# Stack rows ordered by dimension with the four heads side by side, and fewer stack and shift transfers

### What is the reference?

```python
qkv = sn_dense(batch, W_qkv, u_qkv, sigma_qkv)
q, k, v = jnp.split(qkv, 3, axis=-1)
split_heads = lambda t: t.reshape(b, n, h, hd).transpose(0, 2, 1, 3)
q, k, v = (split_heads(q), split_heads(k), split_heads(v))
att = jnp.einsum('bhqd,bhkd->bhqk', q, k) * hd ** (-0.5)
att = jnp.where(causal[None, None] == 0, big_neg, att)
att = jax.nn.softmax(att, axis=-1)
x = jnp.einsum('bhqk,bhkd->bhqd', att, v)
x = sn_dense(x.transpose(0, 2, 1, 3).reshape(b, n, d), W_proj, u_proj, sigma_proj)
x = layernorm(batch + x)
x = layernorm(x + fp8(x / input_scale) * input_scale @ (weight * weight_scale) + bias)
```

### Which lines change?

The columns of the q and k weights are reordered within a group from head by head to dimension by dimension, so that in the scratch the rows of the four heads for one dimension lie together, 8 KB in one piece, where they were four rows of 2 KB, each 16 rows apart. A stack row then is one such piece. Each group's stacks are filled by six loads in place of twelve: three k loads of 48, 32 and 16 partitions, and three q loads that repeat one part over as many partitions. The four shift transfers a half (three rows of one head each) become three (one row of four heads each).

```diff
-                            W["qk"][:, c, :, part * GD:(part + 1) * GD],
-                            qkv_raw[:, c, part * D:(part + 1) * D].rearrange("p (g d) -> p g d", g=NG),
+                            W["qk"][:, c, :, part * GD:(part + 1) * GD].rearrange("p g (d h) -> p g d h", h=HG),
+                            qkv_raw[:, c, part * D:(part + 1) * D].rearrange("p (g h d) -> p g d h", g=NG, h=HG),
                             coef[:, 0:1], None, ALU.mult)
...
     buf = (NG * b + g) % STACKS
-    for r in range(len(Q_PARTS)):
-        rows = slice(r * HD, (r + 1) * HD)
-        for stack, part, first in ((T["k_stack"], K_PARTS[r], GD), (T["q_stack"], Q_PARTS[r], 0)):
-            src = S["qk"][bass.ds(b, 1), g, part, first:first + GD, :]
-            eng.dma_start(stack[buf][rows, :, :], src.rearrange("a (h d) n -> (a d) h n", h=HG)
-                          ).then_inc(T["stack_loaded"][buf], 16)
+    q_stack, k_stack, loaded = T["q_stack"][buf], T["k_stack"][buf], T["stack_loaded"][buf]
+    row = 0
+    for part in range(3):
+        parts = 3 - part
+        rows = slice(row, row + parts * HD)
+        k_rows = S["qk"][b, g, 0:parts, GD:P, :].rearrange("t (d h) n -> t d (h n)", h=HG)
+        eng.dma_start(k_stack[rows, :, :], k_rows).then_inc(loaded, 16)
+        q_rows = S["qk"][b, g, part, 0:GD, :].rearrange("(d h) n -> d (h n)", h=HG)
+        eng.dma_start(q_stack[rows, :, :], q_rows.unsqueeze(0).to_broadcast([parts, HD, HG * N])
+                      ).then_inc(loaded, 16)
+        row += parts * HD
...
-        stack_load = 16 * (len(Q_PARTS) + len(K_PARTS))
-        shift_load = 16 * HG
+        stack_load = 16 * 2 * 3
+        shift_load = 16 * 3
...
-                        for head in range(HG):
-                            sp.dma_start(q_stack[(NG * it + u) % STACKS][ROWS:STACK, head, x * HALF:(x + 1) * HALF],
-                                         shift_t[x][3 * head:3 * head + 3, :]).then_inc(shift_loaded[x], 16)
+                        stack = q_stack[(NG * it + u) % STACKS]
+                        for part in range(3):
+                            sp.dma_start(stack[ROWS + part:ROWS + part + 1, :, x * HALF:(x + 1) * HALF],
+                                         shift_t[x][part:3 * HG:3, :]).then_inc(shift_loaded[x], 16)
```

### What did one profiled run look like?

The page is one execution under the profiler, slowest core; times in us unless marked ns, Lnnn a source line. Parts: engine busy times, 40 slices in busy tenths (PEclk is TensorE's granted clock), DMA queues, the critical chain, the costliest instruction groups (busy, mean ns, idle before and its releaser), DMA issues.

```text
span 2608.1 us, 51150 instructions
## 1 busy us (share of the span) xinstructions
PE 2454.3 (94%) x16660; PEld 1207.0 (46%) x16660; DVE 2041.9 (78%) x6823; ACT 1855.4 (71%) x4292; POOL 983.9 (38%) x1810
## 2 busy tenths in 40 slices
PE   4499999999999999999999999999999999999994
PEld 3244444444444445444444444444444444443333
DVE  2477788788888888888888888888888888888753
ACT  3177777777777777777777777777777777777672
POOL 1122244443334434334443433444343344424243
PEclk8899999999999999999999999999999999999996
DMA  2656545645664664566466456546646654655301
GB/s 87 132 108 107 119 90 118 131 81 126 112 123 92 121 131 78 128 114 121 92 123 131 76 129 114 117 92 127 129 74 133 108 122 92 120 99 74 77 16 61
DMA packets 258137, 275.33 MB, mean 106 GB/s; under 512 B 87248, under 2 KB 187856, under 8 KB 257872
## 3 DMA queue, kind: packets, MB, share of 16 engines
q1 hardware_dynamic: 257872, 272.06, 53.4%
HBM read 169.74 MB, written 100.66 MB: 104 GB/s over the span
## 4 chain that ended last, share of the span: by engine, by line
PE 66%; DVE 14%; ACT 7%; POOL 5%; issue 3%; DMA 2%; SPq 0%; ACTq 0%; DVEq 0%; POOLq 0%
PE a_pv L848 16%; PE a_s L829 16%; PE a_bank L861 13%; PE a_bank L886 6%; DVE a_masked L1025 5%; PE a_bank L906 4%; PE a_bank L891 4%; ACT a_probs L946 3%; PE a_bank L924 3%; DVE p_left L1063 2%; DVE a_row_part L1030 2%; POOL f_xq L1189 2%; PE a_bank L877 2%; POOL f_scaled L1185 2%; PE a_bank L870 1%
## 5 line engine op out<-in xcount | busy, mean ns | idle before, releaser
L946 ACT ACTIVATE a_probs<-a_s 128x512 f32<-128x512 f32 (+3 forms) x3072 | 1404.7, 494 | 446.1 <-PE a_s L829 422.8
L1025 DVE CUSTOM_DVE_ANT_0 a_masked<-a_bank,w_causal 128x128 f32<-128x128 f32 (+3 forms) x2048 | 901.4, 485 | 159.5 <-PE a_bank L861 156.9
L829 PE MATMUL a_s<-a_q,a_k 99*128 99x512 bf16 (+3 forms) x3072 | 992.9, 331 | 21.7 <-ACT a_probs L946 19.1
L861 PE MATMUL a_bank<-a_k,a_q 96*128 96x512 bf16 (+3 forms) x3072 | 790.1, 327 | 33.8 <-DMA a_q<-scratch_qk 22.6
L1030 DVE TENSOR_REDUCE a_row_part<-a_bank 128x1 f32<-128x512 f32 x1024 | 667.8, 683 | 131.3 <-PE a_bank L861 127.0
L1133 POOL TENSOR_SCALAR_AFFINE_SELECT a_probs<-a_probs 128x512 f32<-128x512 f32 x512 | 325.1, 635 | 898.1 <-ACT a_probs L946 898.1
L848 PE MATMUL a_pv<-a_probs,a_v 128*32 128x512 f32 (+3 forms) x6144 | 656.7, 499 | 5.2 <-POOL a_probs L1133 5.2
L829 PEld LDWEIGHTS a_s<-a_q,a_k 99*128 99x128 bf16 x3072 | 289.5, 97 | 645.6 <-ACT a_probs L946 476.3
L861 PEld LDWEIGHTS a_bank<-a_k,a_q 96*128 96x128 bf16 x3072 | 289.4, 98 | 228.2 <-issue 25.2
L886 PE MATMUL a_bank<-p_xt,w_qk 128*128 128x256 f32 x1024 | 274.7, 393 | 30.9 <-DVE p_left L1063 20.0
L1161 POOL TENSOR_TENSOR p_parts<-p_left,p_parts 128x256 bf16<-128x256 f32 x256 | 174.5, 683 | 307.7 <-ACT p_parts L963 307.6
(11 more groups left out here) (92 smaller groups left out, 1877.6 us busy)
## 6 DMA issues: line engine op xcount, KB each, us to landing
scratch_qk<-p_parts SPq DMA_DIRECT2D x96, 512.0 KB, 5.9
a_k<-scratch_qk SPq DMA_DIRECT2D x384, 128.0 KB, 6.7
a_q<-scratch_qk SPq DMA_DIRECT2D x384, 128.0 KB, 7.2
p_xt<-batch_transposed SPq DMA_DIRECT2D x32, 512.0 KB, 5.1
scratch_v<-p_v SPq DMA_DIRECT2D x32, 512.0 KB, 3.4
a_vin<-scratch_v SPq DMA_DIRECT2D x64, 256.0 KB, 9.6
scratch_out<-a_out_n SPq DMA_DIRECT2D x128, 128.0 KB, 2.6
f_x<-L_attn_batch SPq DMA_DIRECT2D x32, 512.0 KB, 4.1
```

Of the source, the lines that this page charges most:

```text
L829: nc.tensor.matmul(s_ps[(HG * s + h) % S_BANKS][:, 0:cols], k_stack[buf][0:STACK, h, kt * P:(kt + 1) * P], q_stack[buf][0:STACK, h, first: ...
L861: last = nc.tensor.matmul(into[:, i * n:(i + 1) * n], q_stack[buf][0:ROWS, h0 + i, qt * P:(qt + 1) * P], k_stack[buf][0:ROWS, h0 + i, k0:k ...
L946: nc.scalar.activation(probs[s % PROBS][:, h, 0:cols], s_ps[(HG * s + h) % S_BANKS][:, 0:cols], ACT.Exp, scale=SCALE).then_inc(exp_done, 1)
L1025: last = nc.vector.tensor_tensor_reduce(out=masked[job.bank][:, i * cols:(i + 1) * cols], in0=from_bank[:, i * cols:(i + 1) * cols], in1=W ...
```

### How fast was the old version?

| | |
|---|---|
| median of 3 runs | 2618.22 us (2613.65 to 2622.58) |
| profiled execution | 2609.78 us, span 2608.1 us |
| busy PE, DVE, ACT, POOL | 2454.3, 2041.9, 1855.4, 983.9 us |
| DMA queue q1 | 257872 packets, 272.06 MB, 53.4% of 16 engines |
| chain that ended last | PE 66%, DVE 14%, ACT 7%, POOL 5%, DMA 2% |
| a_k and a_q from the scratch | 384 issues each, 128 KB each, 6.7 and 7.2 us to landing |
| a_q from a_shift_t | 512 issues, 3 KB each |

### What was expected?

The prediction took TensorE to bound the steady part, with DMA on the path only at the start. From 2618.2 us it took 5 us for the start and 2 us for the steady part: 2611 us, range 2600 to 2621 us.

### What happened to the run time?

The edit cost 21.2% of the run time.

| | before | after |
|---|---|---|
| median | 2619.78 us (2613.65 to 2622.58, 4 runs) | 3172.63 us (3167.95 to 3180.79, 4 runs) |
| ratio | | 1.2117, 95% interval 1.2084 to 1.2151 |
| span of the profiled execution | 2608.1 us | 3166.2 us |
| mean granted TensorE clock | 0.978 | 0.900 |

A forecast was written before the change was run, and what follows sets the result against it.

The forecast's parts named there:

- The bytes stay the same, so the merged loads lie off the path: Steady part: fewer issues, larger packets and one shift transfer fewer lie off the path for nearly all of the run.
- Fewer issues, and long rows that move faster, save 5 us at the start: First load of group 0: six issues finish earlier and 8 KB rows may move faster, 5 us saved.
- the last left 1.4 us earlier and not 2.8: Start: six issues last half as long as twelve, so the last leaves about 2.8 us earlier.
- of which half had been forecast to go: Start: if 8 KB rows move faster, half of the 9.2 us after the last issue may go, an estimate.
- the 2 us forecast for the steady part: Steady part: stores and loads no longer queue behind the stacks, 2 us saved.
- The rival of a late shift row, 0.2 us in each of 128 half groups, 2642 us: Saturated stretches: long packets delay shift rows, adding 26 us, about 2642 us; slower by over 0.3% had chance 0.09.
- the chance of 0.09 for slower: Whole kernel: chance given to a time slower by over 0.3%; within 0.3% had 0.51, faster 0.40.

### Why was the prediction wrong?

**The cause, first.** The six merged loads put the number of parts outermost: 3, 2 or 1. During the first load the DMA share stood at 0.18 to 0.19 for 16 us, which is 3 of 16 engines, so the bytes of a group no longer reached the core at the rate of sixteen. With nothing changed but the order of two dimensions in those loads, 16 outermost and the parts inside, still six loads of 8 KB rows, the kernel took 2609.3 us in place of 3172.6 us.

**The bytes stay the same, so the merged loads lie off the path.** This step failed. That TensorE waited for the stacks once in the whole run was true of the kernel before, where the twelve loads ran on all engines (share 1.10). The prediction carried that slack over to loads of another shape without asking how many engines they would use. Bytes stayed the same, but the 1.5 MB of a group now went mostly through three engines or two, and the first group took 29.4 us from first issue to first use, against 14.3 us before. The start alone lost 15 us where 5 us had been forecast as saved.

**Fewer issues, and long rows that move faster, save 5 us at the start.** This failed too. In the changed kernel the sixth load was issued 3.6 us after the first (the twelfth before: 5.05 us), so the last left 1.4 us earlier and not 2.8, and the gain was lost many times over in the load itself. Long rows alone gave nothing: with twelve loads of 16 partitions, each row in one piece of 8 KB, the engines were as full as before (share 1.07) and moved 127 GB/s, as against 128 with rows of 2 KB; the kernel took 2614.98 us (ratio 1.001). Six loads with the 16 dimensions outermost moved 154 to 160 GB/s and brought the first use to 12.5 us after the first issue. Those 1.8 us are what the last issue was earlier (3.2 us after the first in place of 5.05); after the last issue it was 9.2 us in both traces, of which half had been forecast to go. The whole gain that the idea has in it is 0.14% (ratio 0.9986, interval 0.9975 to 0.9997, that is 0.8 to 6.5 us), and it needs the right dimension outermost. No trace shows the 2 us forecast for the steady part: with 16 outermost TensorE was busy for 986.06 us from 200 to 1200 us, against 986.13 before.

**The rival of a late shift row, 0.2 us in each of 128 half groups, 2642 us.** The place was right, the size was not, and the chance of 0.09 for slower was far too low. TensorE waited 294.7 us for shift rows in 48 waits, 6.1 us each, where the rival had 26 us in all. The shift transfers did not become slow by their new form: on the old loads they left the time at 2611.35 us. They came late in two ways. In 30 of the 48 waits (168 us) SyncE issued the first of the three only 4.5 to 11.5 us after VectorE had the rows ready, 0.03 us before the change; in the example shown, three stores that had taken 2.02 us to issue took 11.34 us, and the shift transfers stand behind them in program order. In the other 18 waits (127 us) the first went out at once, but the three took 1.9 to 12.5 us to issue (about 1.8 us on loads that use all engines), and TensorE could start only 9.5 to 12.3 us after the last issue.

**Where the 558 us between the two profiles went.** The span grew from 2608.1 to 3166.2 us. TensorE's idle time (span less busy) grew from 153.8 to 564.9 us, by 411 us: 295 us are waits for shift rows, 96 us are longer waits for ScalarE (115.3 against 19.1), and 15 us the first load. The waits for ScalarE are in the main DMA too: 13 of them, 5.4 to 11.1 us long and 97 us in sum, each follow a wait of ScalarE for a v store (128.0 us in the run, 18.7 before). At 1236.34 us, for one, TensorE had stood 6.72 us and ScalarE 8.16 us for a v store that was issued behind three shift issues of 9.12 us in sum. The other 147 us are TensorE's own busy time, 2601.3 against 2454.3 us for the same 16660 matmuls. Its granted clock was 0.90 on average against 0.978: after the pause at 1284 us the rows show 0.50, the lower of its two levels (1.2 and 2.4 GHz), and after 55 of the 60 waits of over 2.5 us for shift rows or ScalarE it is 0.50 to 0.52 over the next 3 us. So most waits are paid a second time. With 16 outermost the busy time was back at 2454.2 us.

**A dose.** With the k loads merged and the q loads in six of 16 partitions each, the kernel took 2705.55 us and TensorE waited 31.1 us for shift rows. An estimate shows why so little is left of the loss: at the 26 GB/s an engine seen in the first load, the busiest engine needs 12 us for its 312 KB of a group, and 20 us for the 528 KB of the full change, if the loads run on 3 and 2 engines. From the first load of a group to the next shift transfer there were 12.5 to 19.4 us in the kernel before (median 15.2). The first load fits into that and the second does not. That the loss starts where this slack is used up is a reading of these numbers, and no run moved the slack itself.

The Trainium skill, "DMA: Bandwidth & Descriptors", section "Rules for kernel authors", warns of this form outright: an outermost dimension smaller than 16, for one a leading zero-stride broadcast, "confines the whole DMA to at most c engines", c being its size. The shares of 3 and 2 engines (0.18 to 0.19 and 0.12 to 0.13) and the 2609.3 us with the dimensions exchanged agree. Both the k loads (a stride over the parts) and the q loads (the broadcast) had it.

What stays open is what either of the two would cost alone, the hold-up of SyncE's issues or the late landing behind busy engines, and what it is that holds an issue up: the profile names nothing. Both vanish together when the loads use all engines, and no run took only one away.

### What carries over to other kernels?

Before merging DMAs, look at the outermost dimension of both sides, not only at bytes and the number of transfers: put one outermost whose size is a multiple of 16 and let a small repeat count or part index lie inside. A mean DMA share that fell (53.4% to 29.1%) while waits for DMA grew was the sign of too few engines here; compare the share in a stretch that waits for one load with 1/16, 2/16, 3/16. The damage showed most in small urgent transfers that shared the engines and the issuing queue with the bulk loads.

### What did the runs show that was not expected?

- Each engine moved far more when few were at work: 78 to 80 GB/s at the share of 3 engines (from 94 to 102 us of the changed kernel; 59 to 61 in the 8 us before) and 53 GB/s at that of 2 (110 to 114 us), about 26 GB/s each, against 127 GB/s over 16, about 8 GB/s each, with twelve loads of the same 8 KB rows. So with all engines on loads of 16 partitions something other than the engine or the row length sets the rate; that it rose to 154 to 160 GB/s with loads of 48 and 32 partitions may come from the number of partitions written at a time, or from the q rows that are read once more for each copy; neither was tested alone.
- Shares of DMA time do not measure cost: the kernel with 29.1% had a span of 3166.2 us, those with 53.4% (before) and 45.6% (the 16 dimensions outermost) had 2608.1 and 2603.5 us.
- A DMA issue on SyncE's queue took up to 11.1 us for one shift transfer (median 0.58 us) in the changed kernel; it did not exceed 0.9 us before.
